# Causal attention: the products with V and the relative rows in back-to-back runs, one product for each column tile

### What is the reference?

```python
idx = clip(k - q, -256, 256) + 256
scores = einsum('bhqd,bhkd->bhqk', Q, K) / SCALE
scores = scores + einsum('bhqd,qkd->bhqk', Q, pek[idx]) / SCALE
scores = where(causal, scores, -inf)
attn = softmax(scores)
out = einsum('bhqk,bhkd->bhqd', attn, V)
out = out + einsum('bhqk,qkd->bhqd', attn, pev[idx])
return out @ Wo.T
```

### What was edited?

Before, a unit takes a quarter of a group's products and issues them one at a time, each followed by a score chunk and a far block where the unit has any left. After, a group's products are cut into runs of `tiles` in their old order, so each run has one product for each column tile (the last run of groups 1 to 3 has the two products with the relative rows alone). A run is issued with nothing between its products, after the waits for all of them. A group has 2, 3, 4 and 5 runs, in groups 0 to 3. Each run goes to one of four units, not before the unit that follows the scoring of its last far block; all of group 0 stays in the last of them. The products, their operands and the accumulation are the same.

```diff
+            def weigh_runs(g):
+                tiles = 3 if g % GPH == 0 else 4
+                places = list(range(len(weigh_parts(g))))
+                return [places[x:x + tiles] for x in range(0, len(places), tiles)]
+
+            def weigh_runs_of(g, part):
+                runs, out = weigh_runs(g), []
+                for r, run in enumerate(runs):
+                    far = [b for b in (weigh_parts(g)[n][3] for n in run) if b is not None and b <= 4 * (g % GPH)]
+                    scored_in = [s for s in range(4) for b, _ in quarter(far_blocks(g % GPH), s) if b in far]
+                    own = next(s for s in range(4) if run in quarter(runs, s))
+                    if part == (3 if g % GPH == 0 else max([own] + [s - 1 for s in scored_in])):
+                        out.append(run)
+                return out
+
-            def weigh(t, g, part, n, valid):
+            def weigh(t, g, run, valid):
...
-                if n == 0:
+                if run[0] == 0:
                     pe.wait_ge(turned_out, units(t, 4 * g + 3))
                     if valid(4 * (g - 1)):
                         pe.wait_ge(o_out, groups(t, g - 1))
...
-                left, right, q0, b = parts[n]
-                if b is None:
+                if any(parts[n][3] is None for n in run):
                     pe.wait_ge(w_out, units(t, 4 * g + 3))
-                elif b <= 4 * gi:
-                    bank, count = far_bank(t, g, b)
-                    pe.wait_ge(far_out[bank], count)
-                ct = n % tiles
-                done = nc.tensor.matmul(ps_o[ct * CT:ct * CT + DV, q0:GROUP], left, right[:, q0:GROUP],
-                                        start=n < tiles, stop=n >= len(parts) - tiles, skip_group_check=True)
-                if n == len(parts) - 1:
+                for bank in range(F_BANKS):
+                    counts = [far_bank(t, g, parts[n][3])[1] for n in run
+                              if parts[n][3] is not None and parts[n][3] <= 4 * gi and far_bank(t, g, parts[n][3])[0] == bank]
+                    if counts:
+                        pe.wait_ge(far_out[bank], counts[-1])
+                for n in run:
+                    left, right, q0, _ = parts[n]
+                    ct = n % tiles
+                    done = nc.tensor.matmul(ps_o[ct * CT:ct * CT + DV, q0:GROUP], left, right[:, q0:GROUP],
+                                            start=n < tiles, stop=n >= len(parts) - tiles, skip_group_check=True)
+                if run[-1] == len(parts) - 1:
                     done.then_inc(pv_done[k], 1)
...
-                        places = list(range(len(weigh_parts(g))))
-                        if g % GPH:
-                            weighs += [(g, part, x) for x in quarter(places, part)]
-                        elif part == 3:
-                            weighs += [(g, part, x) for x in places]
+                        weighs += [(part, g, run) for run in weigh_runs_of(g, part)]
                 m = n - LAGS["turn"]
-                first_weighs = [what for what in weighs if what[1] == 0]
-                weighs = [what for what in weighs if what[1] > 0]
+                first_weighs = [what[1:] for what in weighs if what[0] == 0]
+                weighs = [what[1:] for what in weighs if what[0] > 0]
```

### What does the profiler show before the change?

One profiled execution on the slowest core, in us unless ns is written; L12 is line 12 of the kernel. 1 busy time (PEld: TensorE's weight loads), 2 busy tenths in 40 slices (PEclk: granted clock), 3 DMA queues, 4 the chain that ended last, 5 costly groups with the idle time before them and its releaser, 6 DMA issues. The chain is left out here.

```text
span 3588.0 us, 60037 instructions
## 1 busy us (share of the span) xinstructions
PE 3140.3 (88%) x17316; PEld 1476.1 (41%) x17316; DVE 1817.7 (51%) x5709; ACT 1621.5 (45%) x3676; POOL 105.9 (3%) x110
## 2 busy tenths in 40 slices
PE   7486788997769999999989989989989999988999
PEld 4254455665423333333333333333333333325776
DVE  6364662223646555555655555555555555642222
ACT  3253453232345455455545545545555554542332
POOL 3100000000300000000000000000000000000000
PEclk9787888998979899999989999999999998998999
DMA  6868854112655555655555555555556555534100
GB/s 189 155 104 110 105 88 121 37 40 75 185 178 172 167 161 157 175 156 159 169 162 160 166 169 167 169 155 173 164 163 175 163 155 172 166 106 120 48 23 18
DMA packets 521169, 493.19 MB, mean 137 GB/s; under 512 B 131348, under 2 KB 513736, under 8 KB 520904
## 3 DMA queue, kind: packets, MB, share of 16 engines
q1 hardware_dynamic: 520904, 490.41, 52.0%
HBM read 269.98 MB, written 220.21 MB: 137 GB/s over the span
## 5 line engine op out<-in xcount | busy, mean ns | idle before, releaser
L1778 PE MATMUL ca_ps_o<-ca_pt,ca_vh 128*17 128x512 f32 (+3 forms) x2560 | 826.6, 552 | 45.5 <-DVE ca_ot L1355 37.1
L1534 DVE TENSOR_REDUCE ca_top<-ca_ps_s 128x1 f32<-128x512 f32 (+3 forms) x896 | 519.4, 588 | 300.7 <-PE ca_ps_s L1711 293.0
L1653 ACT ACTIVATE ca_pt<-ca_ps_f 128x512 f32<-128x512 f32 (+3 forms) x896 | 456.6, 524 | 245.3 <-PE ca_ps_f L1747 237.9
L1711 PE MATMUL ca_ps_s<-ca_ks,ca_qs 96*128 96x512 bf16 (+3 forms) x1408 | 468.0, 360 | 11.7 <-DVE ca_top L1534 9.4
L1624 ACT ACTIVATE ca_r_sb<-ca_ps_rw 128x256 f32<-128x256 f32 x512 | 196.6, 384 | 453.3 <-PE ca_ps_rw L1693 328.0
L1747 PE MATMUL ca_ps_f<-ca_qs,ca_ks 99*128 99x512 bf16 (+3 forms) x896 | 316.0, 359 | 18.4 <-ACT ca_pt L1653 18.4
L1549 DVE CUSTOM_DVE_ANT_0 ca_p<-ca_ps_s,ca_bias 128x384 f32<-128x384 f32 (+2 forms) x512 | 271.0, 529 | 83.1 <-issue 82.5
L1667 ACT ACTIVATE ca_p<-ca_p,ca_negtop 128x384 f32<-128x384 f32 (+2 forms) x512 | 304.2, 594 | 10.1 <-DVE ca_negtop L1554 10.1
L1624 ACT ACTIVATE ca_pt<-ca_ps_p 128x384 f32<-128x384 f32 x256 | 127.3, 497 | 394.3 <-PE ca_ps_p L1726 394.3
L1711 PEld LDWEIGHTS ca_ps_s<-ca_ks,ca_qs 96*128 96x128 bf16 x1408 | 135.3, 102 | 378.5 <-issue 333.9
L1726 PE MATMUL ca_ps_p<-ca_ident,ca_p 128*128 128x128 f32 x1440 | 270.3, 295 | 9.6 <-ACT ca_qs L1624 8.3
(11 more groups left out here) (208 smaller groups left out, 3882.0 us busy)
## 6 DMA issues: line engine op xcount, KB each, us to landing
prob_rows<-ca_p SPq DMA_DIRECT2D x512, 192.0 KB, 2.8
ca_bias<-bias_rows SPq DMA_DIRECT2D x448, 192.0 KB, 2.7
bias_rows<-ca_r_sb SPq DMA_DIRECT2D x512, 128.0 KB, 1.8
ca_w<-prob_rows SPq DMA_DIRECT2D x512, 128.0 KB, 3.0
wa_ks<-qk_a SPq DMA_DIRECT2D x48, 288.0 KB, 17.8
qk_a<-pa_parts SPq DMA_DIRECT2D x32, 384.0 KB, 2.6
wa_qs<-qk_a SPq DMA_DIRECT2D x48, 256.0 KB, 16.4
qk_b<-pb_parts SPq DMA_DIRECT2D x32, 384.0 KB, 2.7
```

The lines of the kernel that those rows point to most:

```text
L1534: nc.vector.tensor_reduce(top[:, m % 2, c:c + 1], ps_s[:, bank, 0:far[c][1]], AX.X, ALU.max)\
L1653: nc.scalar.activation(pt[:, PT_AT[g % GPH] + b, q0:GROUP], ps_f[:, bank, q0:GROUP], ACT.Exp)\
L1711: nc.tensor.matmul(ps_s[:, bank, 0:keys], qs[0:STACK, k, i * P:(i + 1) * P], ks[0:STACK, k, k0:k0 + keys], start=True, stop=True).then_inc ...
L1778: done = nc.tensor.matmul(ps_o[ct * CT:ct * CT + DV, q0:GROUP], left, right[:, q0:GROUP], start=n < tiles, stop=n >= len(parts) - tiles, s ...
```

### How fast was the old version?

| | |
|---|---|
| time, median of 3 | 3588.68 us (3585.7 to 3594.59) |
| span of the profiled execution | 3588.0 us |
| PE busy | 3140.3 us (88%), 17316 matmul records |
| DVE busy | 1817.7 us (51%) |
| ACT busy | 1621.5 us (45%) |
| DMA | 493.19 MB, mean 137 GB/s |
| causal stage, first to last product with V | 1040.7 to 3219.8 us |

### What was expected?

TensorE's instruction order was taken as the bound. Of 65.8 us a head, 19.1 less work, 5 of new waits and 3 for the clock gave 54.7, 355 us less in all: 3235 us, range 3120 to 3345.

### What happened to the run time?

Change in run time: -8.4%.

The changed kernel takes 3289.23 us (median of 4, 3281.97 to 3293.74) where the kernel before, on the same chip, takes 3591.64 us: a ratio of 0.9156, 95% interval 0.9140 to 0.9172, or 302 us less.

What follows compares the result with a forecast made beforehand.

Steps and rivals of the forecast that it cites:

- this mechanism: Causal stage, products with V: those to different column tiles run beside each other only where nothing stands between them; four span 1.05 us.
- faster: Whole kernel: the outcome of a shorter time than before, given chance 0.96, against same 0.02 and slower 0.02.
- The bound: Causal stage: TensorE, busy 1784 of 1950 us, is the bound, so its instruction order sets the pace.
- The work taken away: Causal stage, products with V on TensorE: 32.3 us a head falls to 13.2, taking off 19.1 a head, 611 us.
- The new waits: Causal stage, TensorE: shorter units bring waits for probability rows and the copy of the sums nearer, costing 5 us a head.
- The clock term: Causal stage, TensorE: gaps lower the granted clock, 0.93 in the stage before, costing 3 us a head.

### Why was the prediction right, and which term was mis-sized?

**The main cause of the gain, shown.** The kernel went from 3591.6 to 3289.2 us because products of 17 columns that go to different column tiles run side by side on TensorE when nothing stands between them: four hold it 0.98 us, as one alone does. With the runs left in place but each run's products sent to one column tile, four hold it 3.54 us and the kernel takes 3780.5 us. With each unit's share of the products left in that unit as before, and only gathered back to back behind its transposes, it takes 3325.1 us, 263 us less of the 302. The prediction named this mechanism, said faster with 0.96, and its range of 3120 to 3345 us holds the time; its middle, 3235 us, was 54 us too low.

The Trainium skill, "TensorE: Matmul & The Clock Gate", section "Measured speedup vs the span model", gives a packed group the time of one matmul and about 4 ns for each further tile, and 2.38 times for three column tiles. This trace agrees with the span and goes further in tiles: 1.05 us for four against 1.03 us for one, and 3.61 us for four in one tile.

**The bound was read rightly for the first part only.** The prediction had TensorE's instruction order set the pace. It mostly did when the work began to go: runs of two products instead of one for each column tile took 263 us off TensorE and 196 off the kernel. The next 204 us (full runs) gave 107, and leaving out six of the 14 runs of a head, 175 us, gave 90. There was no cliff after which other engines bound; half of each microsecond still came back at the end.

**The work taken away was over-sized: 19.1 us a head forecast, 14.1 measured** (452 us over 32 heads). This is the term that was mis-sized. The prediction took 13.2 us, times from a run's start to the next start (0.96 each), from 32.3 us of busy time, in which each product counts its whole record (1.03), also where it lies over the next instruction. Added up from start to next start over the stage's timeline, waits left out (about 1% of the records are missing there), the products held TensorE 28.8 us a head before and 14.4 after. So 3.5 of the 5.0 us were never there to be saved. By busy time it looks like this: the products' own went from 1022.3 to 493.7 us, but the rest of TensorE's grew, 979 to 1056 us, 2.4 a head. Most of that growth is overlap that is gone: the ends of products' records lie over the start of the next instruction for 100 us in the kernel before and for 32 in the changed one, as it has fewer separate issues.

**The new waits had the right size, 5 us a head forecast and 5.0 measured** (159 us over 32), **but mostly by luck.** The prediction put them at the probability rows and the copy of the sums, which shorter units would bring nearer. The wait for these rows grew from 47.0 to 67.4 us and, not named, that for the rows of Q from 21.3 to 46.1; the copy's stayed (37.1 to 37.6). The other 114 us are waits for ACT and DVE: for ACT's exponentials (18.4 to 53.2), the row maxima (9.4 to 28.8), the sums (0.2 to 14.3) and the split maxima (28.9 to 49.5) above all. They do not need shorter units: with the runs in the same places but taking 3.54 us each they were as long (63.1, 26.2, 21.4 and 52.4), while those for transfers were not. The first three were also there when the products stayed in their old units and were only gathered behind the transposes (48.5, 38.7 and 36.5). So these come with taking the products from between the score chunks and far blocks. The wait for the split maxima stayed at 28.8 there, so it comes with moving the runs to other units. That TensorE now reaches score chunks and far blocks in bunches, and outruns the engines that empty their banks, is argued.

**The clock term, 3 us a head, was about twice too large.** The granted clock of the stage went from 0.93 to 0.90. The instructions other than the products, which the change left alone, hold TensorE 33.5 us a head before and 34.0 after, from start to next start. The 14 runs hold it 14.4 us, where their rows at full clock would give 13.5 (13 of 0.98 and one of 0.75). Some of them stood at the lower level of the clock, like this one behind a wait:

```profile
1836.38 1.91 PE L1798 MATMUL ca_ps_o<-ca_pt,ca_vh 128*17 128x512 f32 x8 [2.83 <-DVE ca_ot L1355]
```

So the estimate for the clock is 0.5 + 0.9 = 1.4 us a head, and the 14.1 us measured above already hold it. Put as the prediction put it, the work is 28.8 - 13.5 = 15.3 instead of 19.1, the waits 5.0 instead of 5, the clock 1.4 instead of 3: 8.9 us a head instead of 11.1, with 9.2 measured in the stage (293 over 32). Two errors, 3.8 too much work and 1.6 too much for the clock, partly cancelled; without the second the forecast would have missed by some 50 us more (1.6 over 32 heads).

**What was recoverable.** With the shifted rows' transposes one unit later the changed kernel took 3224.6 us, 66 us less, so that round trip was a real part of the missing gain. With the next head's rows loaded one unit earlier it took 3313.5 us, 26 more: the wait moved to the shifted rows and grew, other waits shrank as much, and the same instructions of TensorE took 21 us longer at a lower granted clock (0.890, 0.900 with the change).

### What carries over to other kernels?

Look at which instructions stand next to each other, not only at how many there are: here narrow products in different column tiles cost next to nothing beside one another (four hold TensorE 0.98 us, one 0.96) and full time when another kind of matmul stands between them. Work out a saving from start-to-start times on both sides or from busy time on both sides, never one minus the other. When much work leaves the engine that sets the pace, do not expect all of it back: here it was three quarters of the first part and about half of the later ones. Products that stand between other steps also keep those steps apart, so look at the waits that appear when they go, and then at the lags of the round trips; one of them, a unit longer, gave 66 us here.

### What did the runs show of the hardware that was not expected?

An earlier load can cost time: with the rows of Q and K issued one unit earlier, the kernel took 26 us more, though TensorE's idle time stayed at 618 and 616 us. Its waits were fewer and longer, its granted clock 0.890 instead of 0.900, and its busy time 21 us longer.

The granted clock of the stage did not follow TensorE's busy share: 0.99 with runs of 3.54 us (busy 88%), 0.93 before (92%), 0.90 with the change (82%), 0.89 with six runs left out (77%). It has a price: with the same runs in the same places the instructions other than the products hold TensorE 31.0 us a head at 0.99 and 34.0 at 0.90. In 2048 to 2056 us of the changed kernel, behind waits of 1.93 and 1.33 us, it is 0.50, the lower of its two levels (1.2 GHz).

```profile
2048.00:2056.00 8.00, 7.01 (x24) 3.09 (x24) 3.47 (x10) 3.50 (x8) 0.00 (x0) 0.50 0.66 180
```
